# The last network of a four-part transformer is moved pair by pair into the attention stage ahead of it; one expert item less; a reordered opening

**Profile.** The page is one execution under the profiler, slowest core; times in us unless marked ns, Lnnn a source line. Parts: engine busy times, 40 slices in busy tenths (PEclk is TensorE's granted clock), DMA queues, the critical chain, the costliest instruction groups (busy, mean ns, idle before and its releaser), DMA issues. The chain is left out here.

```text
span 512.8 us, 8434 instructions
## 1 busy us (share of the span) xinstructions
PE 446.7 (87%) x2606; PEld 373.2 (73%) x2607; DVE 330.6 (64%) x780; ACT 285.0 (56%) x626; POOL 279.0 (54%) x272
## 2 busy tenths in 40 slices
PE   7388999999978997999999978989999899727974
PEld 5276999999866646888888866868888798613543
DVE  3665888888546903444444438998999988442764
ACT  2145787878754553555555544856666564204772
POOL 2306998877851013366666437668879765323200
PEclk9998999999887979999999988999999999867997
DMA  8990000000002014333333343101101100000112
GB/s 253 331 282 1 1 22 22 22 22 22 32 21 92 2 30 122 105 103 106 102 103 102 83 147 90 42 22 42 31 12 33 31 1 1 0 21 1 42 41 82
DMA packets 27651, 33.55 MB, mean 65 GB/s; under 512 B 3104, under 2 KB 23008, under 8 KB 27616
## 3 DMA queue, kind: packets, MB, share of 16 engines
q1 hardware_dynamic: 22048, 21.57, 13.2%
q0 software_dynamic: 3456, 9.44, 6.6%
q10 hardware_dynamic: 2112, 2.10, 1.4%
HBM read 23.66 MB, written 9.44 MB: 65 GB/s over the span
## 5 line engine op out<-in xcount | busy, mean ns | idle before, releaser
L1044 POOL DMA_INDIRECT ffn_gathered_tile<-normed_tokens,ffn_token_of_slot x38 | 36.4, 959 | 47.9 <-PE moe_ps_xt L1059 47.6
L1149 DVE TENSOR_TENSOR moe_at_lo<-moe_ps_at,moe_at_hi 128x256 fp32r<-128x256 f32 x40 | 17.0, 424 | 46.4 <-ACT moe_at_hi L1121 46.4
L286 POOL TENSOR_TENSOR a_scores<-a_scores,a_score_max 128x1024 f32<-128x1024 f32 x16 | 30.5, 1904 | 27.7 <-DVE a_score_max L524 27.6
L1471 POOL TENSOR_TENSOR att_scores<-att_scores,att_recip 128x1024 f32<-128x1024 f32 x16 | 30.4, 1900 | 22.9 <-DVE att_recip L1568 22.9
L1342 PE MATMUL att_ps_y<-a_b_hi,att_pt_hi 128*128 128x256 f32 x128 | 36.9, 288 | 5.5 <-DVE att_pt_lo L1574 5.5
L1462 POOL DMA_INDIRECT att_gathered<-expert_out,slots x32 | 31.8, 995 | 13.4 <-issue 6.8
L1093 PE MATMUL moe_ps_h<-ffn_w_hi,moe_xt_hi 128*128 x80 | 38.3, 479 | 0.8 <-DVE moe_xt_lo L1145 0.8
L1131 ACT COPY moe_expert_tile<-moe_ps_y 128x256 f32<-128x256 f32 x40 | 14.9, 372 | 41.4 <-PE moe_ps_y L1105 41.4
L1342 PE MATMUL att_ps_y<-a_b_hi,att_pt_lo 128*128 128x256 f32 x128 | 36.3, 284 | 0.0
L1342 PE MATMUL att_ps_y<-a_b_lo,att_pt_hi 128*128 128x256 f32 x128 | 36.2, 283 | 0.0
L699 PEld LDWEIGHTS a_ps_o<-a_blockv,a_pt 128*128 128x128 f32 x256 | 29.8, 192 | 2.8 <-ACT a_pt L401 2.8
(11 more groups left out here) (280 smaller groups left out, 1497.3 us busy)
## 6 DMA issues: line engine op xcount, KB each, us to landing
expert_out<-moe_expert_tile SPq DMA_DIRECT2D x40, 128.0 KB, 1.7
ffn_w_lo<-in_w SPq DMA_DIRECT2D x8, 512.0 KB
xres<-in_x ACTq DMA_DIRECT2D x4, 512.0 KB, 8.8
ffn_w_lo<-in_w SPq DMA_DIRECT2D x8, 256.0 KB
normed_tokens<-a_xn SPq DMA_DIRECT2D x16, 128.0 KB, 1.7
out<-xres SPq DMA_DIRECT2D x8, 256.0 KB, 2.2
foldk_wide<-in_wqt SPq DMA_DIRECT2D x4, 256.0 KB, 3.6
att_wide<-in_wo SPq DMA_DIRECT2D x4, 256.0 KB, 3.2
```

What stands on the lines that cost most here:

```text
L286: pool.tensor_tensor(heads(sc[:, p, :]), heads(sc[:, p, :]), wide(mx[:, t % 2, :], KV), ALU.subtract).then_inc(cent, 1)
L1044: pool.indirect_dma_start(xg[:, j % 2, :], None, xn_dram, bass.IndirectOffsetOnAxis(ap=token[:, j:j + 1], axis=0)).then_inc(x_in[j % 2], 16)
L1471: pool.tensor_tensor(heads(sc[:, p, :]), heads(sc[:, p, :]), wide_heads(rc[:, p, :]), ALU.mult).then_inc(normd, 1)
```

**Timings so far.**

- median of 3 runs: 517.61 us (512.86 to 521.97)
- the profiled execution: its time, its span: 514.61 us, 512.8 us
- busy in the span: TensorE (PE), its weight loads (PEld): 446.7 us (87%), 373.2 us (73%)
- VectorE (DVE), ScalarE (ACT), GpSimd (POOL): 330.6 us (64%), 285.0 us (56%), 279.0 us (54%)
- mean granted TensorE clock: 0.943 of full speed

**Task.**

```
x = x + tanh(g_xattn[0]) * L0_xattn(layernorm(x), ctx)   # 16 heads of 16, any NaN replaced by 1/Nkv
x = x + tanh(g_ffn[0])   * moe(layernorm(x))             # 8 experts, 2 of them for each token, silu(gate)*up
x = x + tanh(g_xattn[1]) * L1_xattn(layernorm(x), ctx)   # 16 heads of 64
x = x + tanh(g_ffn[1])   * L1_ffn(layernorm(x))
# L1_ffn, the last network:
s   = einsum('btd,dm->btm', x, Win) + bin_                       # 64 sums of each token
h   = relu(s[..., None] * W1 + b1)                               # 16 units of each sum
g   = einsum('btmh,mh->btm', h, W2) + b2
out = einsum('btm,md->btd', g, Wout) + bout
```

**Patch.** It has three parts.

1. `ITEMS = 40` stays in use for the routing's figures, but the experts' loop runs over `MOST_ITEMS = (2*2048 + 8*127)//128 = 39`, the most that eight rounded-up lists can need.
2. Layer 0's opening: the turns begin at 0 and not at -5. The work of the turns ahead of 0 is written out: the tokens of block 0 are transposed around the check, the queries of the first pair come right behind it, and then the values of block 0 alone; the other blocks' values come one in each later turn. The keys of the first block are masked by VectorE and GpSimd, and not by VectorE alone.
3. `mlp1` is dissolved into `attend1` (now called inside the enlarged `attention1`). The network takes halves of a block, two tiles of 256 tokens at a time; the work of half h begins about two turns after its second tile has its attention, interleaved with the attention of later tiles. The last two halves are finished behind the last tile. Its layer norm goes from VectorE to ScalarE (except the last half), all eight units are weighed and summed by TensorE, the weights are loaded while keys and values are still being folded, and the diagonals are made by ScalarE. To find banks for it, the scores lose their second buffer.

```
 ITEMS = TOPK * NTOK // P + NE
-SLOTS = ITEMS * P
+MOST_ITEMS = (TOPK * NTOK + NE * (P - 1)) // P
+SLOTS = MOST_ITEMS * P
...
-            attention1(nc, c, second, ys_dram, ys_stored, xres, gates, mhalf, slots, wsel, mv1, rs1)
-        mlp1(nc, c, fwin, fwout, xres, gates, mv1, rs1, out)
+            attention1(nc, c, second, ys_dram, ys_stored, xres, gates, mhalf, slots, wsel, mv1, rs1, fwin, fwout, out)
...
@@ layer 0, TensorE
                 transpose_tokens(0)
                 keep_warm(nc, ps_p0[:], warm[:], 8)
+                transpose_tokens(1)
+                transpose_tokens(2)
                 pe.wait_ge(nan_ready, 1)
                 nc.tensor.matmul(ps_bad, late_ones, bad[:], start=True, stop=True).then_inc(nan_counted, 1)
-                for i in range(-3, LAST):
+                transpose_tokens(3)
+                queries(0)
+                pe.wait_ge(ctx_again, 1)
+                pe.wait_ge(wv_in, 16)
+                pe.wait_ge(vdiag, 2)
+                values(0)
+                for i in range(0, LAST):
...
-                    if i == -3:
-                        values(0)
-                        values(1)
                     if i % 2 == 0 and has(i + 2):
                         queries((i + 2) // 2)
-                    if i == 0:
-                        values(2)
-                        values(3)
+                    if i + 1 < B:
+                        values(i + 1)
...
@@ layer 1's attention, TensorE
                     pe.wait_ge(xlo, t + 1)
-                    if t > 1:
-                        pe.wait_ge(copied, t - 1)
+                    if t > 0:
+                        pe.wait_ge(copied, t)
...
-                                mm = nc.tensor.matmul(ps_s[:, p, half, :], l, r, start=(n == 0), stop=(n == KC * PASSES - 1))
+                                mm = nc.tensor.matmul(ps_s[:, half, :], l, r, start=(n == 0), stop=(n == KC * PASSES - 1))
...
+                def mlp_weigh(h, us):
+                    if h == 0:
+                        pe.wait_ge(diagd, UN)
+                    for u in us:
+                        pe.wait_ge(relud, UN * h + u + 1)
+                        mm = nc.tensor.matmul(x_bank(h)[:, 0:N2], wd[:, u, :], hb[:, u, :], start=(u == 0), stop=(u == UN - 1))
+                    mm.then_inc(g_ready, 1)
...
-                turns(((transpose_probs, -2), (scores, 0), (outputs, -2), (transpose_x, 2)), FILLED + 1, TILES + 2)
+                for i in range(FILLED + 1, LAST):
+                    if live(i - 2):
+                        transpose_probs(i - 2, (i - 2) % 2)
+                    if live(i):
+                        scores(i, i % 2)
+                    if i == FILLED + 3:
+                        mlp_bias_row()
+                    if half_at(i - 8) is not None:
+                        mlp_outputs(half_at(i - 8))
+                    if half_at(i - 6) is not None and i < TILES + 2:
+                        mlp_transpose(half_at(i - 6))
+                    if half_at(i - 7) is not None:
+                        mlp_weigh(half_at(i - 7), low_units)
+                    if live(i - 2):
+                        outputs(i - 2, (i - 2) % 2)
+                    if live(i + 2):
+                        transpose_x(i + 2, (i + 2) % 2)
+                    if i == TILES + 1:
+                        mlp_transpose(HALVES - 2)
+                    if half_at(i - 6) is not None:
+                        mlp_sums(half_at(i - 6))
+                    if half_at(i - 7) is not None:
+                        mlp_weigh(half_at(i - 7), high_units)
+                before, last = HALVES - 2, HALVES - 1
+                mlp_transpose(last)
+                mlp_weigh(before, low_units)
+                mlp_sums(last)
+                mlp_weigh(before, high_units)
+                mlp_outputs(before)
+                mlp_weigh(last, low_units)
+                mlp_weigh(last, high_units)
+                mlp_outputs(last)
...
@@ layer 1's attention, ScalarE
-                turns(((x_high, 1), (probs_high, -2), (exponential, -1), (layer_norm, 2), (copy_scores, 0)), FILLED + 1, TILES + 2)
+                for i in range(FILLED + 1, LAST):
...
+                    if half_at(i - 8) is not None:
+                        mlp_g_high(half_at(i - 8))
+                    if live(i + 1):
+                        x_high(i + 1, (i + 1) % 2)
+                    if live(i - 2):
+                        probs_high(i - 2, (i - 2) % 2)
...
+                    if half_at(i - 7) is not None:
+                        mlp_units(half_at(i - 7), low_units)
+                    if live(i - 1):
+                        exponential(i - 1, (i - 1) % 2)
+                    if half_at(i - 6) is not None and i < TILES + 2:
+                        mlp_norm(half_at(i - 6))
...
+                    if live(i + 2):
+                        layer_norm(i + 2, (i + 2) % 2)
+                    if live(i):
+                        copy_scores(i, i % 2)
+                    if half_at(i - 6) is not None and i < TILES + 2:
+                        mlp_x_high(half_at(i - 6))
+                    if half_at(i - 7) is not None:
+                        mlp_units(half_at(i - 7), high_units)
```

More of the change, by code:

```diff
@@ L305, in _ @@
                 pool.tensor_tensor(wql[:], wqs[:], wqh[:].bitcast(F32), ALU.subtract).then_inc(wqlo, 1)
-                for i in range(FIRST, LAST):
+                pool.wait_ge(khi, 1)
+                first_block(pool, bkh, kgh, 1, blocked)
+                pool.wait_ge(klo, 1)
+                first_block(pool, bkl, kgl, 1, blocked)
+                for i in range(0, LAST):
                     if has(i - 1):
@@ L413, in _ @@
                 gate()
-                normed(0)
-                x_high(0)
+                for t in range(TPB):
+                    normed(t)
+                    x_high(t)
                 wq_high()
                 k_high()
-                for i in range(FIRST, LAST):
+                q_high(0)
+                normed(TPB)
+                values(0)
+                wo_high()
+                for i in range(0, LAST):
                     if i % 2 and has(i + 1):
@@ L596, in _ @@
                         q_low((i + 1) // 2)
-                    if has(i + 3):
+                    if has(i + 3) and i + 3 >= TPB:
                         x_low(i + 3)
@@ L1012, in exists @@
         def exists(j):
-            return not isinstance(j, int) or 0 <= j < ITEMS
+            return not isinstance(j, int) or 0 <= j < MOST_ITEMS
         def later(j, n=0):
@@ L1036, in _ @@
                 second.load_narrow(sp, second.sources[2])
-                turns(sp, ((store, -1),), 0, ITEMS + 1)
+                turns(sp, ((store, -1),), 0, MOST_ITEMS + 1)
             @block.gpsimd
@@ L1243, in tile_of, with half_at, banks, x_bank @@
             return xres[:, t:t + 1, :].rearrange("p o c -> p (o c)")
[L1245 to L1249, removed]
+        def half_at(turn):
+            return turn // 2 if turn >= 0 and turn % 2 == 0 and turn // 2 < HALVES else None
+        def banks(h):
+            return {HALVES - 2: ps_p, HALVES - 1: ps_s}.get(h, ps_m)
+        def x_bank(h):
+            return banks(h)[:, 0, :]
+        def s_bank(h):
+            return banks(h)[:, 1, :]
+        def by_k(a):
+            return a.rearrange("p (k n) -> p k n", k=KC)
+        def pair_of(h):
+            return xres[:, HT * h:HT * (h + 1), :]
         kv_banks = (ps_y, ps_x, ps_y, ps_x, ps_y, ps_y, ps_y, ps_y)
-        f_banks = (ps_p, ps_s[:, 1], ps_p, ps_s[:, 1], ps_p, ps_p, ps_s[:, 0], ps_p)
+        f_banks = (ps_p, ps_m) * (PAIRS // 2)
         def projected(j, h):
@@ L1344, in outputs, with mlp_bias_row, mlp_transpose @@
                     mm.then_inc(y_ready, 1)
+                def mlp_bias_row():
+                    pe.wait_ge(gated, 2)
+                    pe.wait_ge(flo, 2 * PAIRS)
+                    nc.tensor.matmul(ps_m[:, 1, 0:C], b2r[:], wor[:].rearrange("p k n -> p (k n)"), start=True, stop=True).then_inc(b2_ready, 1)
+                def mlp_transpose(h):
+                    pe.wait_ge(mlndone, HT * (h + 1))
+                    if h == HALVES - 1:
+                        pe.wait_ge(copied, TILES)
+                    elif h == HALVES - 2:
+                        pe.wait_ge(plo, 2 * TILES)
+                    elif h >= 1:
+                        pe.wait_ge(glo, h)
+                    for u in range(HT):
+                        for k in range(KC):
+                            mm = nc.tensor.transpose(by_k(x_bank(h))[:, k, u * P:(u + 1) * P], mxn[:, u, k * P:(k + 1) * P], c("ident"))
+                    mm.then_inc(mxt_ready, 1)
@@ new lines, in mlp_sums @@
+                def mlp_sums(h):
+                    pe.wait_ge(mxlo, h + 1)
+                    if h == 0:
+                        pe.wait_ge(wlo, 2)
+                        pe.wait_ge(biasd, 1)
+                    elif h < HALVES - 2:
+                        pe.wait_ge(mresd, h)
+                    n = 0
```

(61 more changed lines are left out.)

474 lines of the change are left out of this document (192 added, 282 removed).

**Estimate beforehand.** TensorE and VectorE were taken to bound layer 1's attention, waits the last network. Gains of 13 us (network), 2.5 (item) and 2.5 (opening) sum to 18 from 517.6 us: 499 us, range 488 to 509.

**Effect.** The edit saved 3.4% of the run time.

| | before | after |
|---|---|---|
| median of 4 runs | 517.7 us (512.86 to 521.97) | 499.13 us (497.21 to 504.71) |
| ratio after to before | | 0.966, 95% interval 0.956 to 0.976 |
| span of the profiled execution | 512.8 us | 495.8 us |

The change makes the kernel 18.6 us faster by the medians. To see where the 18.6 us come from, the span is cut at five events that every kernel here has.

A forecast was written before the change was run, and what follows sets the result against it.

The forecast's parts named there:

- its sum of 18 us: Whole kernel: 13 us from the network's move, 2.5 from one item less and 2.5 from the opening, off 517.6 us.
- The network: Last network moved into layer 1's attention: 65 us leave the end, 52 return, 13 us gained.
- The growth of the attention: Layer 1's attention: six halves at 5.5 us lengthen it by 33 us, order between the engines by about 2.
- The 2 us for the engines' order: Layer 1's attention: order between the engines, with one score buffer, was to add about 2 us.
- The tail: Behind the last tile: a serial chain from residual to store, eight units at roughly 0.45 us, about 17 us.
- The opening: Layer 0's start: TensorE idle 2.2 of the 6 us from 40 to 46; 2.5 us counted as gain.
- The item: Experts' loop: one item of forty less saves 2.5 us, since the outputs' starts span 98.6 us.
- The way to be slower: Attention: in-order VectorE and ScalarE queues and one score buffer add 2.5 us to 16 turns; 536 us; slower by over 2% 0.05.

**Why the prediction was right, and which of its terms were not.**

**The main cause of the gain is the last network's move into the attention**: alone it is worth 8.9 us, by its ratio of 0.983 (0.976 to 0.989) to the kernel before. The new opening alone is worth 6.1 us (0.988, 0.979 to 0.997). Running 39 of the experts' items instead of 40 is worth nothing alone (0.9997, 0.996 to 1.004). Together that is 15 us; the whole change's ratio of 0.966 (0.956 to 0.976) is 12 to 23 us of 517.7, so nothing is missing within the intervals. The forecast of 499 us was met (499.13), and so was its sum of 18 us, but that it came so close is luck. By the profiles the network and the item were counted 2.4 and 2.5 us too high and the opening some 3 us too low, and in the profiled execution of the kernel after the check for NaN, near its start, came another 1.5 us earlier because of how the loads arrived.

**The network: 13 us predicted, 10.6 us in the profile.** The prediction took 65 us out at the end, put 35 back into the attention and left a tail of 17. Measured, the 64.1 us behind the attention's last output product became 22.0, and the attention, from the first copy of scores to that product, grew from 127.5 to 159.0 us. So 53.5 of 64.1 us came back: overlapping hardly made the work cheaper. (Two more profiles with the old network have 191.3 and 188.8 us in these two stretches where the kernel before has 191.6, so the gain is 8 to 11 us.) What is gone looks to be the stage's start, about 15 us. In the kernel before, the last output product began at 448.7 us and the network's first sums at 463.69; TensorE worked 1.68 of the 10 us from 450 to 460, at a clock of 0.57. This reading is by accounting: no run kept the network in its own stage with only its start taken out.

**The growth of the attention was nearly the right size for a reason only half right.** The step was: TensorE is almost always busy at full clock, so work put there is paid for nearly in full, 5.5 us for half a block; with 2 us for the engines' order that made 35 us, and 31.5 were measured. Two tiles with half a block of network did go from 14.6 to 19.8 us, 5.2 more. But with half of the weighing taken from TensorE (four of eight units, left out of the result) the attention still took 158.9 us, so TensorE didn't set that pace. VectorE did, in whose order a small step of the network's layer norm stands up to 2.7 us for GpSimd's reciprocal root in every second turn. With that step moved to where the root has long been made, the attention took 155.7 us, two tiles took 18.8 us and TensorE was busy 39.00 of 39 us. Only then did half of the weighing shorten it, to 152.8 us. The two limits are 1 us apart in 20, which is why a busy share of TensorE near one and a count of its work came out nearly right. The 2 us for the engines' order are, for this one wait, 3.3 us (159.0 less 155.7); that is read from the profiles, for the whole kernels' ratios, 0.966 and 0.9665, don't resolve it.

**The tail was mis-sized by 5 us.** It was counted as one half's serial chain, 17 us with eight units at 0.45 us. It took 22.0, because the last two halves stand in it: ScalarE makes 16 units one after the other from 479.1 us on, 7.8 us by the trace (3.9 and 3.9), where 3.6 were counted. These are the two halves' groups in the kernel after from 468 us on (busy, mean ns, idle before and what ended it), and TensorE's weighing of the last half (start, us):

```profile
L1587 ACT ACTIVATE att_mlp_units<-att_ps_scores,att_mlp_unit_bias,cst 128x256 f32<-128x256 f32 x8 | 3.9, 581 | 0.0
L1587 ACT ACTIVATE att_mlp_units<-att_ps_pt,att_mlp_unit_bias,cst 128x256 f32<-128x256 f32 x8 | 3.9, 580 | 2.2 <-PE att_ps_pt L1422 2.2
```

```profile
486.87 3.62 PE L1431 MATMUL att_ps_scores<-att_mlp_units,att_mlp_w_diagonal 128*128 128x256 f32 x16
```

ScalarE starts the last half's units at 483.35 us, but TensorE weighs none of them before 486.87: its order has the outputs of the half before ahead of them. So the weighing, too, stands in the tail, for 3.6 us. No run changed the tail, so how the 5 us are shared between the two isn't shown.

**The opening was undersized: 2.5 us predicted.** Alone it is worth 6.1 us, between 1.4 and 10.7, which doesn't exclude 2.5. The traces show more: with the check for NaN at nearly the same time in both, the old opening took 128.0 us from there to layer 0's last output products and the new one 122.9, 5.1 us less. The step counted only TensorE's idle time just before the steady turns, 2.2 us. It left out what stood further ahead: the old opening made the values of two blocks in front of the first queries, from 25.9 to 31.1 us, and the new one makes one block's behind them, in 2.2 us. The first queries' products started at 31.3 us before and at 24.3 after, 9.8 and 4.3 us behind the check. The parts of the opening were not run one by one, so that this order is what gives the 5.1 us is read from the traces alone.

**The item: 2.5 us predicted, nothing gained.** The expert stage does get 2.5 us shorter, 95.8 instead of 98.3. With 39 items alone layer 1's attention, the next stage, gives it back: its first product waits 2.9 us for TensorE's sequencer instead of 1.2, and its first four records take 2.05 us instead of 1.33; the first scores are copied 24.8 us behind the last expert output instead of 21.9. The step that failed took a shorter loop for a shorter kernel without looking at how the next stage begins. With 40 items and the moved network that stretch is 22.4 us, so it is the item count and not the longer program of the network.

**The way to be slower did not come.** VectorE's and ScalarE's order, with scores waiting for their one buffer, was to add 2.5 us to each of 16 turns, 40 us in all, for 536 us (by the prediction's own terms, 517.6 less 18 and plus 40, it would be 539.6, or 537.6 without the 2 us already in the sum). Of that only VectorE's wait came, with 3.3 us. Between 360 and 450 us of the kernel after, TensorE waits for no copy of scores at all: its only waits are 2.3 us for a low part of the network and 1.0 us for the network's normed tokens.

**What to carry to other kernels.**

A stage that was moved into a busy one came back here at nearly its full work; what was won looks to be the idle time around its start, so measure that before counting on overlap. A busy share near one doesn't tell which limit is on top: with TensorE busy 37.77 of 39 us leaving out half of its weighing brought the attention 0.1 us, and 2.9 us once VectorE's wait was gone; taking that wait away alone brought 3.3 us. Follow a saved loop turn up to the first product of the next stage before you count it.

**What the runs showed of the hardware.**

A VectorE step of two columns, adding a constant to a 128x2 tile, took 1.42 us six times and 0.17 us the last two times, when GpSimd was idle. All eight of them in the kernel after (durations min/median/max in ns, first and last start):

```profile
L1819 DVE TENSOR_SCALAR att_mlp_ln_var_eps<-mlp_mean_var x8: 170/1424/1426, 353.6 to 475.5; 128x2 f32<-128x2 f32 x8
```

One of the long ones beside what GpSimd did then (start, us; two engines of the kernel after):

```profile
411.42 1.43 DVE L1819 TENSOR_SCALAR att_mlp_ln_var_eps<-mlp_mean_var 128x2 f32<-128x2 f32 x1
```

```profile
410.91 1.91 POOL L1682 TENSOR_TENSOR att_scores<-att_scores,att_score_max 128x1024 f32<-128x1024 f32 x1 [1.23 <-DVE att_score_max L1803]
```

The step ends at 412.85 us, when GpSimd's operation on the scores, begun 0.5 us earlier, has ended (412.82); the other five long ones end within 0.03 us of such an operation's end too. The same kind of step on a 128x1 tile took 0.15 us at 398.44 us, in the middle of such an operation (397.91 to 399.82). A reduction of 128x1024 beside them took its usual 1.21 us. The Trainium skill, "SBUF — State Buffer", section "Who interferes with whom", says that VectorE and GpSimd share one pair of ports, that a `tensor_scalar` can take it in a mode that uses both ports when its operands meet that mode's conditions, that the engine that comes second is blocked for the whole of the other's instruction, and that `tensor_reduce` never contends on trn2. The trace agrees for the 128x2 step and the reduction: 1.42 against 0.17 us, and 1.21 us throughout. Why the 128x1 step isn't held no run here shows.
